# Attention values in plain fp32: one head on each column half of TensorE, the turned probabilities copied once

### What does this kernel compute?

```python
# x: (8, 256, 256); 16 heads, latent width 64, rope width 64
kv_latent = layernorm((x_n @ kv_a_w.T)[..., :64])        # 256 tokens x 64, shared by all heads
probs     = softmax(einsum('bqhd,bkhd->bhqk', q, k) * scale)
attn      = einsum('bhqk,bkhd->bqhd', probs, v)          # v = kv_latent @ part of kv_b_w
x = x + attn.reshape(B, S, 16 * 128) @ o_w.T
x = x + ffn(layernorm(x)); x = x + attn_b(layernorm(x)); x = x + ffn(layernorm(x))
```

### Which lines change?

The probabilities are no longer split: the first half is copied by ScalarE, the second by VectorE, each once, into one fp32 buffer. The latents are kept in fp32 (`csv`). The product takes 4 fp32 matmuls of 64 weight columns, head j on column half j, in place of 8 fp32r ones. Both heads' results now lie in the 128 partitions of U, so the copy and the addition that joined the parts are gone; the hi part of U is still taken by ScalarE, at its old place in the list, and the lo part moves from GpSimd to VectorE, to the place where the addition stood. The buffer `gap` is not read or written.

```diff
 PE  def turn_probs(t, s, i):
-    t.need(pe, pt_lo, 16, 2 * (s - 1) + i)
+    t.need(pe, (pt_second, pt_first)[i], 8, s - 1 + i)
 PE  def values(t, s):
-    for j in range(2):
-        cols = slice(j * SEQ, (j + 1) * SEQ)
-        for k in range(TT):
-            pe.matmul(U[:, cols], lhsT=cs[:, k, :], rhs=PT[0][:, s % 2, 2 * k + j, :], ...)
-            last = pe.matmul(U[0:KVL, cols], lhsT=cs[:, k, 0:KVL], rhs=PT[1][:, s % 2, 2 * k + j, :], ...)
+    for k in range(TT):
+        for j in range(2):
+            last = pe.matmul(U[j * KVL:(j + 1) * KVL, 0:SEQ], lhsT=csv[:, k, :],
+                             rhs=PT[:, s % 2, 2 * k + j, :], start=k == 0, stop=k == TT - 1, ...)
 ACT entry, step s:
     probs (first half)
     exps(t, s, 0)
-    u_lower(t, s)
     q_nope(t, s + LEAD)
     exps(t, s, 1)
-    probs(t, s, 1)
     u_split(t, s)            # now reads U, was usum
     q_turned(t, s + LEAD - 1)
 DVE entry, step s:
     maxima, maxima
-    probs(t, s, 0)
     q_turned(t, s + LEAD - 2)
     inverse(t, s, 0)
-    u_sum(t, s)
+    u_rest(t, s)             # waits for u_split of the same step; Us_lo = U - Us_hi
     rope(t, s + LEAD)
     inverse(t, s, 1)
-    probs(t, s, 1)           # PT_lo, second half
+    probs(t, s)              # plain copy of ET, second half
 POOL entry, step s:
-    u_rest(t, s)
```

More of the change, by code:

```diff
@@ L135, in build @@
         E = one(attn, "E", [P, 2, 4, SEQ])
-        PT = pair(attn, "PT", [P, 2, 4, SEQ])
+        PT = one(attn, "PT", [P, 2, 4, SEQ])
         Qt = one(attn, "Qt", [P, 2, G4, P])
         rtmp = one(attn, "rtmp", [P, G4, ROPE])
-        usum = one(attn, "usum", [P, SEQ])
+        csv = one(attn, "csv", [P, TT, KVL])
+        gap = one(attn, "gap", [P, 2, 4, SEQ])
         Us = pair(attn, "Us", [P, 2, SEQ])
@@ L194, in build @@
             "max_done", "exp_done", "rinv_done", "norm_done"))
-        pt_hi, pt_lo = sem("pt_hi"), sem("pt_lo")
-        u_copied, u_summed, u_hi, u_lo = sem("u_copied"), sem("u_summed"), sem("u_hi"), sem("u_lo")
+        pt_first, pt_second = sem("pt_first"), sem("pt_second")
+        u_hi, u_lo = sem("u_hi"), sem("u_lo")
         qnope_done, rope_mul, qtok_done = sem("qnope_done"), sem("rope_mul"), sem("qtok_done")
@@ L203, in build @@
         zscaled, z_done = sem("zscaled"), sem("z_done")
-        c_hi, c_lo, x_added = sem("c_hi"), sem("c_lo"), sem("x_added")
+        c_kept, x_added = sem("c_kept"), sem("x_added")
         basis_loaded, rows_kept = sem("basis_loaded"), sem("rows_kept")
@@ L391, in values @@
             def values(t, s):
-                t.need(pe, pt_lo, 16, 2 * (s - 2) + 2)
-                t.need(pe, u_summed, 8, s - 2)
+                t.need(pe, pt_first, 8, s - 1)
+                t.need(pe, pt_second, 8, s - 1)
+                t.need(pe, u_lo, 8, s - 2)
                 if s == 2:
-                    t.need(pe, c_lo, 1, 1)
-                for j in range(2):
-                    cols = slice(j * SEQ, (j + 1) * SEQ)
-                    for k in range(TT):
[L400 to L403, removed]
+                    t.need(pe, c_kept, 1, 1)
+                for k in range(TT):
+                    for j in range(2):
+                        last = pe.matmul(U[j * KVL:(j + 1) * KVL, 0:SEQ], lhsT=csv[:, k, :],
+                                         rhs=PT[:, s % 2, 2 * k + j, :], start=k == 0, stop=k == TT - 1,
+                                         skip_group_check=True)
                 last.then_inc(u_full, 1)
@@ L518, in chunk @@
                     if k == 0 and least == 0 and j == 0:
-                        pe.wait_ge(u_summed, LAST)
+                        pe.wait_ge(u_lo, LAST)
                     t.need(pe, silu_done, nf, m - 1)
@@ L626, in output_weights, with probs @@
                 last.then_inc(bo_hi, 1)
-            def probs(t, s, i):
-                t.need(act, et_full, 16, 2 * (s - 1) + i + 1)
+            def probs(t, s):
+                t.need(act, et_full, 16, 2 * (s - 1) + 1)
                 t.need(act, u_full, 8, s - 2)
-                copy(PT[0][:, (s - 1) % 2, :, i * P:(i + 1) * P], ET.rearrange("p (a q) -> p a q", q=P)) \
-                    .then_inc(pt_hi, 1)
+                copy(PT[:, (s - 1) % 2, :, 0:P], ET.rearrange("p (a q) -> p a q", q=P)).then_inc(pt_first, 1)
             def exps(t, s, i):
@@ L644, in exps, with u_split @@
                 last.then_inc(exp_done, 1)
-            def u_lower(t, s):
+            def u_split(t, s):
                 t.need(act, u_full, 8, s - 1)
[L649 to L655, removed]
                 t.need(act, o_added, 8, s - 3)
-                copy(Us[0][:, s % 2, :], usum[:]).then_inc(u_hi, 1)
+                copy(Us[0][:, s % 2, :], U[:, 0:SEQ]).then_inc(u_hi, 1)
             def tap_products(t, m):
@@ L701, in entry @@
                     if 1 <= n <= LAST:
-                        probs(t, s, 0)
+                        probs(t, s)
                     if n < LAST:
                         exps(t, s, 0)
-                    if 2 <= n <= LAST + 1:
-                        u_lower(t, s)
                     if n + LEAD < LAST:
@@ L711, in entry @@
                         t.need(act, z_done, 2, 2)
-                        copy(cs[:, :, 0:KVL],
+                        copy(csv[:],
                              zc[:, bass.ds(b * TT * KVL, TT * KVL)].rearrange("p (i f) -> p i f", f=KVL)) \
-                            .then_inc(c_hi, 1)
+                            .then_inc(c_kept, 1)
                     if n < LAST:
                         exps(t, s, 1)
-                    if 1 <= n <= LAST:
-                        probs(t, s, 1)
                     if s == 3 and least + 1 < NB:
@@ L896, in inverse, with probs, u_rest @@
                     .then_inc(rinv_done, 1)
[L898 to L910, removed]
+            def probs(t, s):
+                t.need(dve, et_full, 16, 2 * (s - 1) + 2)
+                t.need(dve, u_full, 8, s - 2)
+                dve.tensor_copy(PT[:, (s - 1) % 2, :, P:SEQ], ET.rearrange("p (a q) -> p a q", q=P)) \
+                    .then_inc(pt_second, 1)
+            def u_rest(t, s):
+                t.need(dve, u_hi, 8, s - 1)
+                minus(Us[1][:, s % 2, :], U[:, 0:SEQ], Us[0][:, s % 2, :]).then_inc(u_lo, 1)
             def rope(t, dq):
@@ L985, in entry @@
                         split_q(t, 1)
[L986 to L990, removed]
                     if least == NB and s == 2:
@@ L1174, in normalise @@
                                    ALU.mult).then_inc(norm_done, 1)
[L1176 to L1180, removed]
             def tap_sum(t, m):
```

### Where does the old version spend its time?

One profiled execution on the slowest core, in us unless ns is written; L12 is line 12 of the kernel. 1 busy time (PEld: TensorE's weight loads), 2 busy tenths in 40 slices (PEclk: granted clock), 3 DMA queues, 4 the chain that ended last, 5 costly groups with the idle time before them and its releaser, 6 DMA issues.

```text
span 824.1 us, 16289 instructions
## 1 busy us (share of the span) xinstructions
PE 782.6 (95%) x5176; PEld 696.5 (85%) x5176; DVE 596.9 (72%) x1351; ACT 516.2 (63%) x1376; POOL 363.9 (44%) x420
## 2 busy tenths in 40 slices
PE   9889989999899998999998899999999999999997
PEld 6569979889798897989987788888788888888886
DVE  3799999999999999999898845353366665445333
ACT  2579989988898898999998733232223333233322
POOL 3277887978879787897786200000000000000000
PEclk9999999999999999999999999999999999999999
DMA  9400101001001010010100110000000000000000
GB/s 297 150 1 2 60 2 44 16 0 58 0 4 54 0 58 0 0 58 1 59 2 21 56 73 1 1 0 0 1 1 1 0 1 1 1 27 25 0 26 26
DMA packets 12430, 23.21 MB, mean 28 GB/s; under 512 B 1952, under 2 KB 9760, under 8 KB 12128
## 3 DMA queue, kind: packets, MB, share of 16 engines
q1 hardware_dynamic: 12240, 22.30, 7.9%
q10 hardware_dynamic: 144, 0.33, 0.1%
HBM read 17.38 MB, written 2.10 MB: 24 GB/s over the span
## 4 chain that ended last, share of the span: by engine, by line
PE 59%; DVE 17%; issue 12%; ACT 11%; DVEq 0%; POOL 0%; ACTq 0%; POOLq 0%
PE ps L75 16%; PE ps L76 16%; PE ps L77 16%; PE ps L273 5%; ACT E L642 4%; DVE negmax L889 4%; DVE PT_lo L790 2%; ACT PT_hi L587 2%; DVE QT_lo L790 2%; DVE usum L909 2%; ACT usum L587 1%; ACT sprod L587 1%; DVE rtmp L920 1%; PE ps L402 1%; PE ps L400 1%
## 5 line engine op out<-in xcount | busy, mean ns | idle before, releaser
L1173 POOL TENSOR_TENSOR E<-E,rinv 128x512 f32<-128x512 f32 x128 | 133.5, 1043 | 43.8 <-DVE rinv L895 43.7
L1047 DVE SCALAR_TENSOR_TENSOR htmp<-ps,silu 128x512 f32<-128x512 f32 x64 | 44.3, 691 | 137.9 <-PE ps L77 128.7
L1221 POOL TENSOR_TENSOR mrstd<-mvare,half 128x4 f32<-128x4 f32 x12 | 16.0, 1332 | 272.8 <-DVE mvare L1024 272.8
L587 ACT ACTIVATE H_hi<-htmp 128x512 fp32r<-128x512 f32 x80 | 50.6, 633 | 126.8 <-DVE htmp L1047 126.8
L642 ACT ACTIVATE E<-ps,negmax 128x256 f32<-128x256 f32 x256 | 119.1, 477 | 8.5 <-DVE negmax L889 7.7
L751 ACT ACTIVATE silu<-ps 128x512 f32<-128x512 f32 x80 | 47.8, 598 | 103.2 <-PE ps L77 103.2
L273 PE MATMUL ps<-ident,E 128*128 128x128 f32 x512 | 78.8, 276 | 28.7 <-DVE PT_lo L790 28.4
L790 DVE TENSOR_TENSOR PT_lo<-ps,PT_hi 128x512 fp32r<-128x512 f32 x128 | 87.4, 683 | 9.9 <-ACT PT_hi L587 7.0
L587 ACT ACTIVATE PT_hi<-ps 128x512 fp32r<-128x512 f32 x128 | 77.2, 603 | 24.3 <-PE ps L273 23.2
L273 PEld LDWEIGHTS ps<-ident,E 128*128 128x128 f32 x512 | 56.6, 141 | 39.6 <-issue 39.1
L889 DVE TENSOR_REDUCE negmax<-ps 128x2 f32<-128x512 f32 x128 | 84.6, 682 | 4.5 <-PE ps L77 3.0
(11 more groups left out here) (172 smaller groups left out, 2425.5 us busy)
## 6 DMA issues: line engine op xcount, KB each, us to landing
basis_s<-in_basis SPq DMA_DIRECT2D x8, 768.0 KB, 4.6
Wn<-rows_s SPq DMA_DIRECT2D x8, 384.0 KB, 3.1
wo_s<-in_wo SPq DMA_DIRECT2D x1, 2048.0 KB, 15.2
out_x<-X SPq DMA_DIRECT2D x4, 512.0 KB, 2.9
wqb_s<-in_wqb SPq DMA_DIRECT2D x2, 768.0 KB, 7.0
X<-in_x SPq DMA_DIRECT2D x1, 1536.0 KB, 19.1
wconv_s<-in_w_conv SPq DMA_DIRECT2D x1, 1024.0 KB, 4.7
X<-in_x SPq DMA_DIRECT2D x2, 256.0 KB, 4.7
```

The costliest lines, as they stand in the source:

```text
L587: return act.activation(dst, src, ACT.Copy, **kw)
L1173: pool.tensor_tensor(e, e, rinv[:, s % 2, 2 * i:2 * i + 2].unsqueeze(2).broadcast_to([P, 2, SEQ]), ALU.mult).then_inc(norm_done, 1)
```

### What were the times without the change?

| what | value |
|---|---|
| time, median of 3 | 826.66 us (826.17 to 827.2) |
| profiled execution: its time / its span | 826.2 us / 824.1 us |
| TensorE busy, whole span | 782.6 us (95%) |
| VectorE / ScalarE / GpSimd busy, whole span | 596.9 / 516.2 / 363.9 us |
| busy in 200 to 400 us: PE, DVE, ACT, POOL | 188.8, 188.8, 184.2, 165.3 of 200 us |
| granted TensorE clock | 0.998 |
| DVE PT_lo from PSUM, 128x512 | x128, 683 ns each |
| DVE usum, 64x256 | x128, 412 ns each |
| values product: PT_hi, PT_lo matmuls | x256, 300 ns; x256, 280 ns |

### What was predicted before the run?

It took a new wait loop through TensorE, ScalarE and VectorE to bound attention: 6.2 us plus extra work in some steps, 6.4 to 6.5 us on average against 6.37, 5 us more over 64 steps; 831 us, between 806 and 856.

### Faster or slower?

New time over old: 1.0129, so slower.

The changed kernel takes 837.47 us (837.01 to 837.61, four runs) against 826.83 us for the kernel before in the same runs: 1.3% slower, ratio 1.0129 with a 95% interval of 1.0111 to 1.0146, or 10.6 us.

What follows compares the result with a forecast made beforehand.

Steps and rivals of the forecast that it cites:

- The loop: Attention: VectorE's rope, reciprocal and second probability copy wait behind U's lo part, so 6.2 us until the next turning, 5.64 before.
- the product's time on TensorE: Attention step: eight recorded fp32 matmuls on two interleaved halves take 0.82 to 0.9 us, against 0.93 before.
- TensorE hardly gains: Attention step: the fp32 product saves TensorE little, 0.82 to 0.9 us against 0.93 for the eight old starts.
- The rate: Probability product in attention: two interleaved fp32 halves go at about 0.103 us per recorded instruction, two per call.
- The average step: Attention: a step takes 6.4 to 6.5 us on average, against 6.37 before; 64 x (6.45 - 6.37) is 5 us more.
- The allowance on top of the loop for steps with extra work: Attention: step 3's query split and the latents lengthen some steps, 0.2 to 0.3 us above the 6.2 us loop.
- ScalarE's relief: Attention: ScalarE loses 0.60 + 0.76 us a step, so spline products that lengthened half the steps fit its slack.
- The other side: Attention: if the loop is shorter, TensorE alone binds and the kernel ends at about 797 us; faster by over 0.2%: 0.36.
- The 26 us taken as idle time: Attention: TensorE idles about 26 us in all before turning probabilities, on the second half's lo part.

### Why was the prediction right in direction and wrong in size?

**The main cause.** The change made the kernel 1.3% slower (837.47 against 826.83 us) because VectorE's lo part of U was put ahead of the rope products and of the second probability copy, while ScalarE takes the hi part it waits for only at the end of its own step. TensorE cannot turn the next probabilities before that copy. With the hi part taken right after the first exponentials, and nothing else altered, the changed kernel took 0.968 of the time of the kernel before; with the lo part taken last instead, 0.966. So this order costs 4.5%, some 37 us. The fp32 product costs a further 1.5 to 1.9%, some 12 to 16 us, as the runs with 8 fp32r matmuls in its place showed (lo parts and the heads' separation left out). Against both stands what the change took off the engines: with the hi part early and the fp32r product, the ratio was 0.952. In per cent of the time before: -4.8 + 1.65 + 4.5 = +1.3.

**The loop was foreseen, and it is there.** The forecast followed the chain turning, product, query, ScalarE's query copy and exponentials, hi part, lo part, rope, copy, next turning, and put 6.2 us on it. In the trace it is 6.49 us (303.34 to 309.83). Behind the query each piece came out as read: query copy to the end of the exponentials 1.18 us for 1.2, hi part to lo part 0.42 for 0.43, lo part to rope 0.34 for 0.34, rope and reciprocal 0.74 for 0.75, copy 0.67 for 0.68, last handoff 0.14.

**The step that failed is the product's time on TensorE.** The forecast had it at 0.82 to 0.9 us against 0.93 before, "TensorE hardly gains", and the query ending 2.7 us after the turning. The query ended 305.92 + 0.39 - 303.34 = 2.97 us after it. The rate was right: with the product issued twice, the second eight recorded matmuls took 0.87 us. What was missing is a fixed cost around them: 0.18 us more between turning and product, 0.14 us between product and query, 0.10 us in the first gap of the query, 0.42 us in all. By the medians over the steps the three distances are 0.56, 1.01 and 0.34 us where they were 0.38, 1.02 and 0.23, so the net is 0.27 us a step in the wrong direction. In some 60 steps that is 16 us, and it stands inside the loop.

The rate was taken from a stretch at the kernel's start where such matmuls follow only each other, in which no edge shows. Yet the kernel before also has plain fp32 matmuls of this shape, all on one half, between full-width matmuls:

```profile
28.51 0.63 PE L273 MATMUL ps<-ident,xn 128*128 128x128 f32 x4 [1.51 <-DVE ql L790]
29.07 1.94 PE L311 MATMUL ps<-wo_s,wv_s 128*64 128x256 f32 x8
30.94 0.50 PE L75 MATMUL ps<-Wq_hi,ql_hi 128*128 128x512 f32 x1
31.28 0.40 PE L76 MATMUL ps<-Wq_lo,ql_hi 128*128 128x512 f32 x1
...
43.12 1.08 PE L311 MATMUL ps<-wo_s,wv_s 128*64 128x256 f32 x4
44.13 0.41 PE L75 MATMUL ps<-Wa_hi,xaT_hi 128*128 128x320 f32 x1
```

They start 0.56 us after the turning, the query's first gap is 0.34 us, and 4 take 1.01 us to the next full-width matmul where 8 take 1.87: 0.215 us each and 0.15 us fixed. These are the same three edges, so the term could be read before the change.

The Trainium skill, "TensorEngine Tiling (Array Packing)", section Key Properties, says that a change of the tiling mode drains TensorE. The 0.42 us around the fp32 product fit that, but no run tells half the columns from plain fp32 as their cause: in the kernel before, fp32r matmuls of 128 and of 64 weight columns alternate 0.11 to 0.12 us apart, with no such edge.

```profile
302.67 0.28 PE L402 MATMUL ps<-PT_lo,cs 128*64 128x256 f32 x1
302.79 0.28 PE L400 MATMUL ps<-PT_hi,cs 128*128 128x256 f32 x1
302.91 0.28 PE L402 MATMUL ps<-PT_lo,cs 128*64 128x256 f32 x1
```

**The average step came out less wrong, by luck.** 6.4 to 6.5 us were forecast and 6.55 measured. The allowance on top of the loop for steps with extra work, 0.2 to 0.3 us, was right: the 58th start of Us_hi is at 448.2 us, so the first 57 distances are 6.74 us on average, 0.25 above the loop's 6.49, where they were 6.45 before (432.4 us). The last six, in steps without a query, take 4.72 us each where they took 5.56, and the forecast had them as long as the others. 57 x 0.29 - 6 x 0.84 = 11.5 us. So 831 us was forecast and 837.5 came, within the range of 806 to 856, but the loss was 10.6 us where 4.3 had been put.

**ScalarE's relief was there.** The forecast had its spline products moving into its slack. In the trace ScalarE waits for TensorE ahead of its first probability copy in 59 steps, 62.7 us in all.

**The other side was real.** The forecast named 797 us if TensorE alone bound. The kernels with the opened loop, the hi part early or the lo part last, took 0.968 and 0.966 of the kernel before, which is 799 to 800 us where the kernel before takes 826.8. That is near, by two errors that cancel: TensorE's product was put too short by 0.3 us a step, and its idle time before too small. The 26 us taken as idle time came from rows of matmuls, whose ends are modelled: one that occupies TensorE for 0.117 us is drawn 0.28 us long and can hide 0.16 us of a gap. The weight loads of all turnings in the kernel before have 41.1 us in 74 waits, of which 74 x 0.16 = 12 us may have been hidden so. As an estimate, 6.37 - 41.1/64 + 0.25 = 5.98 us, and 6.00 was measured with the loop open.

**What stays open.** That the halves overlap is inferred from rates, 0.109 us for each recorded matmul on two halves against 0.215 on one; the run with the four calls ordered head by head took the same time and did not tell it apart. Why the two ends cost 0.42 us in just these three places, and whether half the columns or plain fp32 brings it, was not tried.

### What carries over to other kernels?

When work moves between engines, follow each wait of the new place to when its releaser stands in that engine's own list, and then look at what stands behind the wait; here 105.7 us of a freed engine went into one wait, and one line moved on either engine turned +1.3% into -3.2%. Time the loop by start-to-start distances and read TensorE's idle time from its weight loads as well as its matmuls. Price a change of the matmul's form with its edges, from a place where the other form stands before and behind; this kernel had one at 28 to 45 us.

### What did the runs show of the hardware?

Going from full-width matmuls to plain fp32 ones of 64 weight columns and back cost 0.42 us each time, at a granted clock of 0.997; the two outer parts, 0.18 and 0.10 us, were the same for 8 and 16 matmuls between. Recorded fp32 matmuls of 64 weight columns and 256 moving columns followed each other at 0.109 us on two halves and at 0.215 us on one, and it made no difference whether the calls alternated between the halves or came head by head (1.01 and 1.02 us for eight). VectorE's plain copy of 128x512 from PSUM took 0.67 us, as long as the subtraction before (0.68 us): leaving out the second operand saved nothing, only the second instruction did.
